# Attention output normalised in feature order, with the sums spread through DRAM

**Trace summary.** The page is one execution under the profiler, slowest core; times in us unless marked ns, Lnnn a source line. Parts: engine busy times, 40 slices in busy tenths (PEclk is TensorE's granted clock), DMA queues, the critical chain, the costliest instruction groups (busy, mean ns, idle before and its releaser), DMA issues.

```text
span 617.0 us, 14993 instructions
## 1 busy us (share of the span) xinstructions
PE 595.1 (96%) x5572; PEld 515.5 (84%) x5572; DVE 441.2 (71%) x808; ACT 341.2 (55%) x720; POOL 301.2 (49%) x371
## 2 busy tenths in 40 slices
PE   8878999999999999999989999999999999999993
PEld 8756777777777777777658999999999999999993
DVE  7585877888877887877763567767666766776764
ACT  3325767667767667777764454444544455444441
POOL 7222234334324334433301666777667766677743
PEclk9898999999999999999999999999999999999997
DMA  6966886767886777786311010011111111001110
GB/s 166 271 195 162 245 241 188 222 180 207 210 230 210 207 190 207 187 231 190 89 32 42 2 43 31 15 42 42 42 42 42 42 42 42 23 20 42 44 44 34
DMA packets 39659, 73.11 MB, mean 118 GB/s; under 512 B 4648, under 2 KB 17576, under 8 KB 39624
## 3 DMA queue, kind: packets, MB, share of 16 engines
q1 hardware_dynamic: 39624, 72.64, 41.5%
HBM read 42.60 MB, written 29.43 MB: 117 GB/s over the span
## 4 chain that ended last, share of the span: by engine, by line
PE 90%; DVE 4%; issue 1%; DMA 1%; SPq 1%; POOL 1%; ACT 1%; DVEq 0%; POOLq 0%; ACTq 0%
PE g L811 23%; PE mx L811 15%; PE st L811 14%; PE pv L1050 10%; PE st L1034 8%; PE pv L811 7%; PE mx L992 6%; DVE neg_max L672 3%; PE g L872 2%; PE g L846 2%; PE g L929 1%; PE pv L867 1%; PE g L836 1%; DMA qs<-nmt 1%; PE mx L836 1%
## 5 line engine op out<-in xcount | busy, mean ns | idle before, releaser
L672 DVE TENSOR_REDUCE neg_max<-mx 128x4 f32<-128x1024 f32 x128 | 156.4, 1222 | 52.8 <-PE mx L992 52.2
L521 ACT ACTIVATE prob<-st 128x1024 f32<-128x1024 f32 x124 | 127.1, 1025 | 83.9 <-PE st L1034 80.4
L453 POOL TENSOR_TENSOR qs<-prob,qs 128x256 fp32r<-128x256 f32 x128 | 104.9, 824 | 83.4 <-ACT qs L597 83.0
L597 ACT ACTIVATE qs<-prob 128x256 fp32r<-128x256 f32 x128 | 53.3, 416 | 125.6 <-DVE prob L753 125.6
L811 PE MATMUL st<-xn,w_ffn 128*128 128x256 f32 x768 | 100.9, 281 | 0.0
L811 PE MATMUL mx<-xn,w_ffn 128*128 128x256 f32 x768 | 99.9, 279 | 0.0
L811 PEld LDWEIGHTS mx<-xn,w_ffn 128*128 128x128 f32 x768 | 93.8, 188 | 0.4 <-issue 0.4
L811 PEld LDWEIGHTS st<-xn,w_ffn 128*128 128x128 f32 x768 | 93.7, 188 | 0.0
L1050 PE MATMUL pv<-prob,v 128*32 128x256 f32 x1024 | 68.6, 385 | 1.7 <-ACT pv_sb L528 1.7
L811 PE MATMUL pv<-w_ffn,qs 128*128 128x256 f32 x384 | 65.4, 278 | 1.0 <-POOL qs L453 1.0
L811 PE MATMUL g<-w_ffn,qs 128*128 128x256 f32 x384 | 65.0, 277 | 0.0
(11 more groups left out here) (96 smaller groups left out, 885.3 us busy)
## 6 DMA issues: line engine op xcount, KB each, us to landing
qs<-qk_scratch SPq DMA_DIRECT2D x64, 192.0 KB, 4.4
ks<-qk_scratch SPq DMA_DIRECT2D x64, 192.0 KB, 5.0
qk_scratch<-qn SPq DMA_DIRECT2D x16, 512.0 KB, 2.8
qk_scratch<-kn SPq DMA_DIRECT2D x16, 512.0 KB, 5.6
crow<-cond_rows SPq DMA_DIRECT2D x16, 384.0 KB, 3.7
x_sb<-in_x SPq DMA_DIRECT2D x16, 256.0 KB, 4.7
qk_scratch<-qn SPq DMA_DIRECT2D x16, 256.0 KB, 3.5
qk_scratch<-kn SPq DMA_DIRECT2D x16, 256.0 KB, 6.0
```

Source lines behind the costliest of these rows:

```text
L453: gp.tensor_tensor(h_lo[:, j, :], h_full[:, j, :], plain(h_hi[:, j, :]), ALU.subtract).then_inc(hl_done[j], 1)
L521: sc.activation(prob[:, k:k + 2, :, :].rearrange("p k t q -> p (k t q)"), scores(u, i)[:].rearrange("p e n -> p (e n)"), ACT.Exp, scale=SC ...
L597: sc.activation(h_hi[:, j, :], h_full[:, j, :], ACT.Copy).then_inc(hh_done[j], 1)
L672: ve.reduce_max(neg_max[:, u // HS, :, 0, u % HS, :], mx[:].rearrange("p e (t k) -> p e t k", t=TT), AX.X, negate=True).then_inc(max_done[ ...
```

**Old kernel.**

| what | value |
|---|---|
| time, median of 3 (lowest, highest) | 617.66 us (617.57, 618.59) |
| the profiled execution's own time | 618.83 us |
| span of its profile | 617.0 us |
| busy: PE, PEld, DVE, ACT, POOL | 595.1, 515.5, 441.2, 341.2, 301.2 us |
| chain that ended last | PE 90%, DVE 4%, issue 1%, DMA 1% |
| 225 to 280 us, busy: PE, DVE, ACT, POOL | 55.00, 43.82, 38.82, 21.95 us |
| 225 to 280 us: granted TensorE clock, DMA share | 1.00, 0.75 |
| one attention step, from a slot 0 at 209.81 us to the next at 228.25 us | 18.4 us |
| six matmuls of a projection, on the chain | 0.69 to 0.88 us |

**Task.**

```python
q = split(x @ W_q.T); k = split(x @ W_k.T); v = split(x @ W_v.T)
attn = softmax(scale * einsum('bnqd,bnkd->bnqk', q, k), axis=-1)
o = einsum('bnqk,bnkd->bnqd', attn, v)
o = o.transpose(0, 2, 1, 3).reshape(b, l, dm)
x = x + a_alpha * (o @ W_o.T)
```

**Change tried.** The transposes are gone. The sums are written from `pv_sb` to DRAM and read back, each spread over the 16 partitions of its head (two stores of 4 rows and one load of 128 partitions by 512 elements for each sequence). VectorE takes the reciprocal of the whole loaded tile. GpSimd clears the rows that hold sums by a column of ones and zeros, adds the two pairs of groups into one tile, and multiplies by the reciprocals. ScalarE makes the high part from that tile, VectorE the low part. The rows of `W_o` are reordered on the host to match. The projection of sequence `i-2`, not `i-1`, runs in step `i`, half in slot 5 and half in slot 7. The second half of the value projection moves from slot 1 to slot 3, and the copy of the values to slot 4. The last sequence's normalising and projection fall in the first two steps of the feed-forward stage. `FIRST` goes from 2 to 4, so two more steps are unrolled. Two tiles are dropped for room.

```diff
+            def store_sums(b, par):                      # sync
+                wait(sp, pv_done[NG - 1], b + 1)
+                for c in range(2):
+                    sp.dma_start(den_dram[par, :, c, :],
+                                 pv_sb[DH * (1 - c):P:2 * DH, par, 2 * c:2 * c + 2, :].rearrange("k m q -> k (m q)")).then_inc(den_out[par], 16)
+            def load_sums(b, par):
+                wait_dma(sp, den_out, b, par, 2)
+                if has(b - 1):
+                    apart(sp)
+                    wait(sp, o_done, b)
+                sp.dma_start(o_den[:].rearrange("p m q -> p (m q)"),
+                             den_dram[par].rearrange("k c x -> (k c) x").unsqueeze(1).to_broadcast([2 * GRP, DH, KT * L])).then_inc(den_in[par], 16)
...
+            def own_rows(b, par):                        # gpsimd
+                for c in range(2):
+                    heads = pv_sb[:, par, 2 * c:2 * c + 2, :]
+                    op = gp.tensor_scalar(heads, heads, rows_of[:, c:c + 1], None, ALU.mult)
+                op.then_inc(part_done, 1)
+            def both_heads(b, par):
+                gp.tensor_tensor(o_full[:], pv_sb[:, par, 0:2, :], pv_sb[:, par, 2:4, :], ALU.add).then_inc(sum_done, 1)
+            def by_sums(b):
+                gp.tensor_tensor(o_full[:], o_full[:], o_den[:], ALU.mult).then_inc(o_done, 1)
...
                 if has(i - 2):
-                    add_attention(i - 2)
+                    normalise(i - 2, p)
                 if has_norm(i + 3):
                     both_parts(q, i + 3, i)
+                if has(i - 3):
+                    add_attention(i - 3)
...
+            def high_output(b):                          # scalar, slot 2
+                wait(act, o_done, b + 1)
+                sc.activation(ot[:, 0, :, :], o_full[:], ACT.Copy).then_inc(ot_hi, 1)
...
-            def divide(t, src, i):                       # vector
-                ve.reciprocal(rec[:, t, :], src[:].rearrange("p (h c) -> p h c", c=2 * DH)[:, :, DH]).then_inc(rec_done[t], 1)
-                ve.tensor_tensor(o_tok[:, t, :].rearrange("p (h c) -> p h c", c=DH), ..., ALU.mult).then_inc(o_done[t], 1)
+            def reciprocals(b, par):
+                wait_dma(dve, den_in, b, par, 1)
+                apart(dve)
+                ve.reciprocal(o_den[:], o_den[:]).then_inc(rec_done, 1)
+            def low_output(b):
+                wait(dve, ot_hi, b + 1)
+                ve.tensor_tensor(ot[:, 1, :, :], o_full[:], plain(ot[:, 0, :, :]), ALU.subtract).then_inc(ot_split, 1)
...
                     if u == 7 and has(i + 3):
                         low_part(qn, g_b, q_hi, q_split, i + 4)
                     if has(i + 1):
                         maxima(u, i + 1)
...
+                    if u == 3 and has(i - 2):
+                        low_output(i - 2)
...
+                    if u == 6 and has(i - 1) and has(i):
+                        reciprocals(i - 1, q)
...
-            def transposed_values(t, dst, i, par):       # tensor
-                for grp in range(NG):
-                    op = te.transpose(dst[:, grp * P:(grp + 1) * P], pv_sb[:, par, grp, t * P:(t + 1) * P], ident[:])
-                op.then_inc(at_ready[t], 1)
+            def attention_output(t, b):
+                if t == 0:
+                    wait(pe, ot_split, b + 1)
+                    if has(b - 1):
+                        wait(pe, y_scaled, b + 1)
+                op = by_tokens(g_c, lambda l, k: ot[:, l, k, :], 3, t)
+                if t == TT - 1:
+                    op.then_inc(y_ready, 1)
...
                     by_tokens(g_a, lambda l, k: xn[:, q, l, k, :], 2, 0)
+                if u == V_SLOT and has(i + 1) and has_pair(i):
                     by_tokens(g_a, lambda l, k: xn[:, q, l, k, :], 2, 1).then_inc(v_ready, 1)
...
-                        for t in range(TT):
-                            for k in range(KT):
-                                op = te.transpose(g_c[:, k * L + t * P:k * L + (t + 1) * P], o_tok[:, t, k * P:(k + 1) * P], ident[:])
+                    if has(i - 2):
+                        attention_output(0, i - 2)       # slot 5
...
-                        by_tokens(g_c, lambda l, k: ot[:, l, k, :], 3, 0)
-                        by_tokens(g_c, lambda l, k: ot[:, l, k, :], 3, 1).then_inc(y_ready, 1)
+                    if has(i - 2):
+                        attention_output(1, i - 2)       # slot 7
```

More of the change, by code:

```diff
@@ L40 @@
 EARLY_SLOTS = {0: (0,), 3: (1, 2), 5: (3,)}
+V_SLOT = 3
 EARLY = 4
+LAST_O = 6
 FIRST_OUTPUTS = {4: (0,), 5: (1, 2), 6: (3, 4), 7: (5,)}
@@ L51 @@
 FRONT = 3
-FIRST, LAST = 2, B - 7
+FIRST, LAST = 4, B - 7
 WFIRST = 1
@@ L108, in build @@
         pv_sb = sb("pv_sb", [P, 2, NG, L])
-        rec = sb("rec", [P, TT, HEADS])
-        o_tok = sb("o_tok", [P, TT, D])
+        o_full = sb("o_full", [P, KT, L])
+        o_den = sb("o_den", [P, KT, L])
+        rows_of = sb("rows_of", [P, 2])
         ot = sb("ot", [P, 2, KT, L], f32r)
@@ L122, in build @@
         vecs, rows = pv_sb[0:B, 0, :, :], pv_sb[0:B, 1, :, :]
-        row_tmp = [o_tok[0:B, 0, :], o_tok[0:B, 1, :], tmp[0:B, 0, :], tmp[0:B, 1, :]]
+        row_tmp = [o_full[0:B, 0, :], o_full[0:B, 1, :], tmp[0:B, 0, :], tmp[0:B, 1, :]]
         h_hi, h_lo = qs
@@ L132, in build @@
         qk_dram = nc.dram_tensor("qk_scratch", (2, 2, SUBS, P, KT * L), f32, kind="Internal").ap()
+        den_dram = nc.dram_tensor("den_scratch", (2, GRP, 2, KT * L), f32, kind="Internal").ap()
         crow_dram = nc.dram_tensor("cond_rows", (B, 4, D), f32, kind="Internal").ap()
@@ L166, in build @@
         pv_ready, pv_done = sems("pv_ready", NG), sems("pv_done", NG)
-        at_ready, rec_done, o_done = sems("at_ready", TT), sems("rec_done", TT), sems("o_done", TT)
-        ot_ready, ot_hi, ot_split = sem("ot_ready"), sem("ot_hi"), sem("ot_split")
+        den_out, den_in, rows_done = sems("den_out", 2), sems("den_in", 2), sem("rows_done")
+        rec_done, part_done, sum_done, o_done = sem("rec_done"), sem("part_done"), sem("sum_done"), sem("o_done")
+        ot_hi, ot_split = sem("ot_hi"), sem("ot_split")
         alpha_in, y_ready = sems("alpha_in", 2), sem("y_ready")
@@ L264, in _ @@
                     sp.dma_start(vecs, a["vecs"].partition_broadcast(B)).then_inc(const_in, 16)
-                    sp.dma_start(weight_bc[:], a["vecs"][1].partition_broadcast(P)).then_inc(const_in, 16)
+                    sp.dma_start(weight_sq[:], a["vecs"][1].partition_broadcast(P)).then_inc(const_in, 16)
             for p in range(2):
@@ L309, in step @@
                     load_maxima(1, i, p)
+                if has(i - 1):
+                    store_sums(i - 1, q)
                 if isinstance(i, int) and i == 0:
@@ L336, in step @@
                         gather(1, ks, k_out, 1, i + 2, p)
+                if has(i - 1):
+                    load_sums(i - 1, q)
                 if has(i + 1):
@@ L422, in add_attention, with normalise @@
                 gp.tensor_tensor(x_sb[:, b, :, :], x_sb[:, b, :, :], tmp[:], ALU.add).then_inc(x2_ready, 1)
+            def own_rows(b, par):
[4 more added lines that the diff above has]
+            def both_heads(b, par):
+                wait(pool, part_done, b + 1)
+                apart(pool)
+                gp.tensor_tensor(o_full[:], pv_sb[:, par, 0:2, :], pv_sb[:, par, 2:4, :], ALU.add).then_inc(sum_done, 1)
+            def by_sums(b):
+                wait(pool, sum_done, b + 1)
+                gp.tensor_tensor(o_full[:], o_full[:], o_den[:], ALU.mult).then_inc(o_done, 1)
+            def normalise(b, par):
+                wait(pool, rec_done, b + 1)
+                if has(b - 1):
+                    apart(pool)
+                    wait(pool, ot_split, b)
+                apart(pool)
+                own_rows(b, par)
+                both_heads(b, par)
+                by_sums(b)
             def step(i, p):
@@ L426, in step @@
                 if has(i - 2):
-                    add_attention(i - 2)
+                    normalise(i - 2, p)
                 if has_norm(i + 3):
                     both_parts(q, i + 3, i)
+                if has(i - 3):
+                    add_attention(i - 3)
+                if isinstance(i, int) and i == 0:
+                    pool.wait_ge(rows_done, 1)
                 if splits_weights(i):
@@ L457, in ffn_step @@
                         low(j)
-                    if j == EARLY - 1 and isinstance(b, int) and b == 0:
-                        add_attention(B - 1)
+                    if isinstance(b, int) and b == 0 and j == 1:
+                        add_attention(B - 2)
+                    if isinstance(b, int) and b == 1:
+                        if j == 0:
+                            pool.wait_ge(rec_done, B)
+                            pool.wait_ge(ot_split, B - 1)
+                            own_rows(B - 1, 1)
+                        if j == 1:
+                            both_heads(B - 1, 1)
+                        if j == 2:
```

(104 more changed lines are left out.)

7 lines of the change are left out of this document (removed).

**Effect.** Change in run time: +10.8%.

The kernel after takes 686.44 us (median of 4, 684.44 to 689.96) against 618.12 us for the kernel before in the same rounds: 1.1084 times as long, with an interval of 1.1047 to 1.112. I had forecast 627 us and a range up to 643.

What follows compares the result with a forecast made beforehand. TensorE, never resting in attention, was taken to bound it: 1.61 us a step won, about 2.2 lost standing for VectorE, net 0.6 over 15 steps or 9 us, perhaps 1 us more in feed-forward; 627 us, range 602 to 643.

Steps and rivals of the forecast that it cites:

- The reciprocal costs 3.1 to 3.4 us: VectorE, between the maxima of slots 6 and 7: reciprocal over 512 elements a partition, near 5.8 ns each, against 1.3 us removed.
- TensorE stands 2.2 us a step before slot 0's maxima scores, and that is all it costs: Slot 6 to slot 0 scores: VectorE needs 7.0 us, TensorE wants 4.8; the stand exceeds the 1.61 us won.
- the way of the forecast: From slot 6's score matmuls to slot 0's: VectorE's needs summed to 7.0 us, set against TensorE's, 5.55 us before the change.
- The sum stores and the spread load have room: Attention step: two sum stores, spread load, four added GpSimd operations and later projection fit; GpSimd is busy 38%.
- Twelve transposes are worth 1.61 us a step, about 26 us: TensorE's chain in attention: transposes of 1.02 and 0.59 us go, over 16 batches, if nothing else fills the room.
- The last sequence adds about 1 us to the feed-forward stage: Feed-forward stage: the one reciprocal and the normalising there may add 1 us.

**Why the prediction was wrong.**

The forecast was slower, 627 us; it is slower, by 68 us and not by 9. The main cause of the outcome is VectorE held up behind slot 6's maxima by two things that add up. One is the 3.35 us reciprocal over 128x512, worth about 43 us: without reciprocal and VectorE's wait for the sums the kernel took 621.7 us, with such a reciprocal and no wait 664.3 us. The other is the wait for the load of the sums, worth about 20 us: 641.5 us with the wait and only a 16-element reciprocal. Of these, 17 us came back when the load was issued ahead of four gathers (624.4 us). The stores, the load and all of GpSimd's added work are still in the kernel of 621.7 us, so by themselves they cost no more than the dropped transposes gave.

In the kernel after both lie in one closed loop, through the DMA queue and VectorE and past TensorE. In the step read, the load lands after 6.3 us, the reciprocal takes 3.35, the low part of the queries 0.64, and then the queue issues for 12.1 us before it comes to the next load: 22.5 us, where a step was 18.4. In the two steps before it the chain went by slot 7's maxima and TensorE instead, and they took 23.0 and 23.2 us.

- **The reciprocal costs 3.1 to 3.4 us.** Right: 3,353 ns. From 16 elements in 250 ns, the fixed part taken from other VectorE instructions, came 5.8 ns an element; between the two lengths it is (3353 - 250) / 496 = 6.3 ns. The Trainium skill, VectorE: DVE Perf Modes, under "First, the fixed hardware budget", says that the reciprocal is an iterated division in the pipe with a repeat count of 8; the trace agrees that an element costs far more than in a simple operation, 6.3 ns where the reduction takes 1.04 ns.
- **TensorE stands 2.2 us a step before slot 0's maxima scores, and that is all it costs.** The stand is right in kind and near in size: 2.42 us in the step shown. Wrong was to take that one stand as the price. The low part of the queries comes after the reciprocal, and behind it in the queue come the gathers, the maxima rows, the stores of the sums and the next load, so the reciprocal counts in full: with it cut to 16 elements the loop took 19.4 us in place of 22.5, which is the 3.1 us by which it got shorter. The same delay reaches slot 4, whose scores wait for the maxima rows. With only the wait for the load left, TensorE stood about 0.9 us there; with the reciprocal alone added to the kernel before, also 0.9 us in each of the steps where it stood. That kernel took 647.9 against 620.6 us, 1.8 us for each reciprocal, where the way of the forecast gives 1.5 (VectorE's 7.0 us less TensorE's 5.55).
- **The sum stores and the spread load have room.** Wrong, and the largest omission of the sum, which put them at nothing. The load is issued behind four gathers and lands 6.3 us later, when VectorE's slot 6 is over; VectorE takes its work in order, so a late small load stops the maxima. With the load issued ahead of the gathers the kernel with the short reciprocal went from 641.5 to 624.4 us. The Trainium skill, DMA: Bandwidth & Descriptors, under "Two DMAs through the same engine are not ordered", says that within one queue of one DMA engine descriptors start in order. The runs fit that, as the load went late or in time with its place alone; they don't separate it from the 1.9 us that issuing the four gathers takes.
- **Twelve transposes are worth 1.61 us a step, about 26 us.** Wrong as a gain. Without reciprocal and wait, a step was 18.3 us against 18.4, and the attention stage 3.6 us shorter over all. TensorE filled 90% of the chain before, but with its work gone it waited for ScalarE's exponentials, the maxima rows and the low part of the normed input, a little each. With the second half of the values put back in slot 1 it stayed so (623.2 us). Which of these waits is the floor is open.
- **The last sequence adds about 1 us to the feed-forward stage.** Too small: that part is 292.7 us against 286.4, and 293 to 294 in every kernel built on the change. In the kernel with neither reciprocal nor wait the stands over 0.3 us are 0.7 and 2.4 us for GpSimd's low parts, the longer one behind the clearing of rows, 0.6 us for the normed input and 0.3 us for the output's low part.
- **The clock** wasn't in the sum. It fell to 0.56 to 0.79 behind the stands shown, and the slowed matmuls look like 2 us a step lost. They aren't: with the stand filled by other matmuls the clock was 0.979 over the span and the time 686.7 us, unchanged.

In numbers: about -4 us for the attention stage without the two, +43 for the length, +20 for the wait, +7 for the feed-forward stage make 66 us; 68 are measured. The forecast had -26, +33, nothing and +1. The kernel with the unwaited reciprocal had 13 of them, not 16, so its part is rather larger and the overlap of the two rather more than the sum tells.

**What to carry to other kernels.**

Put every iterated operation on the tile with the fewest elements a partition: the same sums cost 2 x 250 ns as 16 columns and 3.35 us once spread over 512. In a pipeline whose engines take work in order, ask of each new wait what stands behind it on that engine, of each new load what is issued ahead of it, and whether the two close a loop: round such a loop every microsecond counts in full. A 96% busy engine is worth shortening only by what the next constraint leaves; here that was almost nothing, and a step's second and third constraints must be read before a saving is booked.

**What the runs showed of the hardware.**

- A reciprocal on VectorE takes 250 ns for 16 elements a partition, 3,353 ns for 512.
- On GpSimd a multiply of 128x512 by a column took 1,569 ns, a product of two 128x512 tiles 1,274 ns.
- In the kernel after, seven stands of TensorE of 2.0 to 2.8 us between 150 and 300 us were each followed by a granted clock of 0.50 to 0.86 of full speed over the next 5 us. One of 2.15 us, at 109 us, left it at 1.00. Stands of 1.26 us, in the kernel before with the reciprocal added, left it at 1.00, while in the kernel with an unwaited reciprocal one of 1.41 us was followed by 0.50 and one of 1.67 us by 1.00. So the length of a stand alone didn't tell what the clock would do.
- A granted clock regained (0.979 in place of 0.935) was worth nothing in time, 686.7 against 686.4 us, where the step hung on a loop through the DMA queue.
- In the kernel after the spread load of 256 KB took 6.05 to 8.3 us to land in the steady steps, and 3.5 us at the end of the attention stage (380.8 us), where no gathers were left.
